# A fused decoder layer on one core: cross-attention queries as split f32r products, and a new order of work between the two attentions

## What was changed

x1T, the normed input turned, and M are each kept as a high f32r term and an f32r remainder, the remainder being one VectorE subtraction from PSUM for each of 4 tiles and 8 pairs. The query is six f32r products (hi.hi, hi.lo, lo.hi for each half of the 256 rows) in place of two f32 ones. The step of the chain at round 14 moves to 16, and its last steps (bu 7, am 8) go behind unit 0's scores. Units 0 and 1 are written out by hand on TensorE, ScalarE and VectorE, with the last group's product with the values and its sum, the last chain steps, M of pair 7 and tile 2's projection inside them. GpSimd scales unit 0 ahead of the last self-attention group. MT_sb takes the place of part of `lat`; group 7's turned maxima go to bank 5 and its sum to bank 7.

```diff
--- before.py
+++ after.py
@@ -64,8 +64,10 @@
         x1 = sb("x1", [P, NT, D])
-        x1T = sb("x1T", [P, 2, T])
-        M_sb = sb("M_sb", [P, 2, NPAIR, P])
+        x1T_hi = sb("x1T_hi", [P, 2, T], F32R)
+        x1T_lo = sb("x1T_lo", [P, 2, T], F32R)
+        M_hi = sb("M_hi", [P, 2, NPAIR, P], F32R)
+        M_lo = sb("M_lo", [P, 2, NPAIR, P], F32R)
         U_sb = sb("U_sb", [P, NPAIR, D])
...
@@ -88,13 +90,14 @@
         B_sb = sb("B_sb", [P, 2, DC], scope=early)
-        MT_sb = sb("MT_sb", [P, D], scope=early)
         rcp = sb("rcp", [P, 2, SEQ], scope=early)
...
         f2_sb = sb("f2_sb", [P, F2_N], scope=early)
         lat = sb("lat", [P, T], scope=early)
+        MT_sb = lat[:, 0:D]
         kvb_sb = sb("kvb_sb", [P, 4 * NKC, DC], scope=early)
...
@@ -191,6 +194,8 @@
         M_out = sem("M_out")
+        Mlo_out = sem("Mlo_out")
+        xTlo_sb = sem("xTlo_sb")
         U_out = sem("U_out")
...
@@ -248,7 +253,7 @@
         def chain_round(r):
...
-            return r if r < 14 else (None if r < 16 else r - 2)
+            return r if r < 14 else (14 if r == 16 else None)
...
         def _(sp):
@@ -354,12 +359,6 @@
             pool.dma_start(w2T[:].rearrange("p e h -> p (e h)"), w2).then_inc(ld_moe, 16)
-            g.memset(before[:], 1.0).then_inc(const2, 1)
-            pool.wait_ge(const2, 1)
-            g.affine_select(out=before[:], in_=before[:], pattern=[[1, NE], [-1, NE]], compare_op=ALU.is_gt, fill=0.0,
-                            base=0, channel_multiplier=0).then_inc(const2, 1)
-            attn_normed(7)
-            pool.wait_ge(cn_sb, 8)
             def normalised(n, qt):
...
@@ -388,6 +387,16 @@
                     normalised(n, 1)
+                if n == 0:
+                    attn_normed(7)
+                if n == 2:
+                    pool.wait_ge(cn_sb, 8)
+                    pool.wait_ge(U_out, NPAIR)
+                    g.memset(before[:], 1.0).then_inc(const2, 1)
+                    pool.wait_ge(const2, 1)
+                    g.affine_select(out=before[:], in_=before[:], pattern=[[1, NE], [-1, NE]], compare_op=ALU.is_gt,
+                                    fill=0.0, base=0, channel_multiplier=0).then_inc(const2, 1)
             for e in range(4, NE):
...
@@ -402,6 +411,14 @@
         def scaled_bank(q):
             return (3, 7)[q % 2] if q < NE else (7, 1)[q % 2]
+        def maxima_bank(i):
+            return 5 if i == 7 else 7
+        def sum_place(i):
+            return ps[:, 7 if i == NGRP - 1 else 4, SEQ:2 * SEQ]
         def query_bank(n):
...
@@ -502,9 +519,9 @@
                 if i == 7:
-                    pe.wait_ge(r_sb[0], 2)
+                    pe.wait_ge(U_out, 7)
                 for u in range(2):
-                    mm = pe.transpose(ps[:, 7, u * P:(u + 1) * P],
+                    mm = pe.transpose(ps[:, maxima_bank(i), u * P:(u + 1) * P],
                                       mpad[:, i % 2, u, :, :].rearrange("p h s -> p (h s)"), ident)
...
@@ -526,7 +543,7 @@
             def attn_sum(i):
...
                 pe.wait_ge(ct_sb, i + 1)
-                pe.matmul(ps[:, 4, SEQ:2 * SEQ], sel, CT[:, gg, b * SEQ:(b + 1) * SEQ], start=True, stop=True).then_inc(sum_ps, 1)
+                pe.matmul(sum_place(i), sel, CT[:, gg, b * SEQ:(b + 1) * SEQ], start=True, stop=True).then_inc(sum_ps, 1)
             def attn_proj(t):
...
@@ -535,7 +552,7 @@
                 if t == 2:
-                    pe.wait_ge(nT_sb[0], 2)
+                    pe.wait_ge(Mlo_out, NPAIR)
                 if t == 3:
...
@@ -591,7 +608,7 @@
                     if p >= 2:
-                        pe.wait_ge(M_out, p - 1)
+                        pe.wait_ge(Mlo_out, p - 1)
                     if p % 2 == 1:
...
@@ -599,6 +616,8 @@
                         pe.wait_ge(ld_wb[p // 2], 16)
+                    if p == NPAIR - 1:
+                        pe.wait_ge(qm_sb, NGRP)
                     mm = step_A(p)
...
@@ -607,6 +626,8 @@
                 pe.wait_ge(A_out, p + 1)
+                if p == NPAIR - 1:
+                    pe.wait_ge(xqlo_sb, 2)
                 if p >= 1:
...
@@ -625,7 +646,7 @@
             def last_M():
                 pe.wait_ge(MT_out, NPAIR)
-                pe.wait_ge(nT_sb[0], 2)
+                pe.wait_ge(rcp_sb, NGRP)
                 for cc in range(2):
...
@@ -655,7 +676,7 @@
                 if r == 2 * NGRP + 1:
-                    pe.wait_ge(nT_sb[0], 1)
+                    pe.wait_ge(xTlo_sb, 1)
                     normed_T(0, x1, 1, 7)
...
             def query(n):
@@ -663,18 +684,27 @@
                     pe.wait_ge(nT_sb[0], 2)
+                    pe.wait_ge(MT_out, NPAIR - 1)
+                    pe.wait_ge(A_out, NPAIR)
+                if n == 2:
                     pe.wait_ge(MT_out, NPAIR)
-                    pe.wait_ge(U_out, NPAIR)
+                if n == 0:
+                    pe.wait_ge(Mlo_out, NPAIR - 2)
+                    pe.wait_ge(xTlo_sb, 2)
                 if n == NPAIR - 1:
-                    pe.wait_ge(M_out, NPAIR)
+                    pe.wait_ge(Mlo_out, NPAIR)
                 if n == NPAIR:
                     pe.wait_ge(nT_sb[0], 4)
+                    pe.wait_ge(xTlo_sb, 4)
                 if n >= 2:
...
                     pe.wait_ge(ctxn_sb, n - 3)
+                terms = ((M_hi, x1T_hi), (M_hi, x1T_lo), (M_lo, x1T_hi))
                 for c in range(2):
-                    mm = pe.matmul(ps[:, query_bank(n), 0:SEQ], M_sb[:, c, p, :], x1T[:, c, b * SEQ:(b + 1) * SEQ], start=(c == 0), stop=(c == 1))
+                    for i, (m, x) in enumerate(terms):
+                        mm = pe.matmul(ps[:, query_bank(n), 0:SEQ], m[:, c, p, :], x[:, c, b * SEQ:(b + 1) * SEQ],
+                                       start=(c == 0 and i == 0), stop=(c == 1 and i == 2))
                 mm.then_inc(q_ps, 1)
...
             def xscores(n, qt):
@@ -703,7 +733,7 @@
                     if hh == 0:
-                        pe.wait_ge(rcp_sb, NGRP)
+                        pe.wait_ge(ct_sb, NGRP)
                     else:
...
@@ -735,7 +765,7 @@
                 if t == 0 and p == 0:
-                    pe.wait_ge(nT_sb[0], NT)
+                    pe.wait_ge(xTlo_sb, NT)
                 if t == 1 and p == 0:
...
@@ -818,13 +848,25 @@
             query(1)
-            for n in range(NUNIT):
+            xscores(0, 0)
+            xscores(0, 1)
+            attn_pv(NGRP - 1)
+            chain_bu(NPAIR - 1)
+            attn_sum(NGRP - 1)
+            chain_am(NPAIR)
+            xscores(1, 0)
+            probs_T(0, 0, 0)
+            probs_T(0, 0, 1)
+            xscores(1, 1)
+            last_M()
+            query(2)
+            probs_T(0, 1, 0)
+            probs_T(0, 1, 1)
+            attn_proj(2)
+            query(3)
+            for n in range(2, NUNIT):
                 for r in range(4):
-                    if n == 0 and r == 0:
-                        attn_pv(NGRP - 1)
-                    if n == 0 and r == 1:
-                        attn_sum(NGRP - 1)
-                        last_M()
                     if r == 0:
...
@@ -836,13 +878,13 @@
-                    if n in (2, 3) and r == 0:
-                        attn_proj(n)
+                    if n == 3 and r == 0:
+                        attn_proj(3)
                     if n == 5 and r in (1, 3):
...
                         else:
-                            pe.wait_ge(nT_sb[0], 3)
+                            pe.wait_ge(xTlo_sb, 3)
                         normed_T(0, x1, 2 + r // 2, 7)
...
@@ -955,12 +997,12 @@
                         act.wait_ge(bu_ps, p)
-                    a.activation(MT_sb[:], ps[:, 6, D:2 * D], ACT.Copy).then_inc(MT_out, 1)
+                    a.activation(MT_sb, ps[:, 6, D:2 * D], ACT.Copy).then_inc(MT_out, 1)
             def chain_bu(p):
...
                 if p >= 1:
-                    a.activation(M_sb[:, :, p - 1, :], ps[:, 6, D:2 * D].rearrange("p (c m) -> p c m", c=2),
+                    a.activation(M_hi[:, :, p - 1, :], ps[:, 6, D:2 * D].rearrange("p (c m) -> p c m", c=2),
                                  ACT.Copy).then_inc(M_out, 1)
...
@@ -987,7 +1029,7 @@
                 if r in (2 * NGRP, 2 * NGRP + 1):
-                    normed_T(0, x1T, r - 2 * NGRP, 7)
+                    normed_T(0, x1T_hi, r - 2 * NGRP, 7)
             def query_out(n):
...
@@ -1034,13 +1076,22 @@
             query_out(1)
-            for n in range(NUNIT):
-                if n == 0:
-                    attn_ct(NGRP - 1)
-                if n == 0:
-                    act.wait_ge(bu_ps, NPAIR + 1)
-                    a.activation(M_sb[:, :, NPAIR - 1, :], ps[:, 7, 0:D].rearrange("p (c m) -> p c m", c=2),
-                                 ACT.Copy).then_inc(M_out, 1)
+            xexp(0, 0)
+            attn_ct(NGRP - 1)
+            chain_bu(NPAIR - 1)
+            xexp(0, 1)
+            chain_am(NPAIR)
+            turned(0, 0)
+            xexp(1, 0)
```

(51 more changed lines are left out.)

## The computation

```python
def xattn(hidden_q, kv_c, Wq, w_kc_q, w_kc_kv, W_qr, W_kr, Wo):   # H = 16 heads
    q_hk = (hidden_q @ Wq.T).reshape(b, s, H, K)
    q_big = einsum('bshk,hkq->bshq', q_hk, w_kc_q)
    kv_rope = kv_c * cos[None] + _rotate_half(kv_c) * sin[None]
    q_r = einsum('bshq,hqr->bhsr', q_big, W_qr)
    k_r = einsum('bld,hdr->bhlr', kv_rope, W_kr)
    scores = einsum('bhsr,bhlr->bhsl', q_r, k_r)
    attn = softmax(scores, axis=-1)
    ctx_c = einsum('bhsl,bld->bhsd', attn, kv_rope)
    ctx_lat = einsum('bhsd,hkd->bshk', ctx_c, w_kc_kv)
    return ctx_lat.reshape(b, s, H * K) @ Wo.T

x = layernorm(x + self_attention(x))
x = layernorm(x + xattn(x, ctx_512, ...))
x = layernorm(x + moe(x))
```

## The kernel as it stood

| | |
|---|---|
| median of 3 runs | 238.9 us (238.66 to 252.04) |
| the profiled execution's own time | 239.55 us |
| span of the profile | 237.8 us |
| TensorE busy | 219.3 us, 92% |
| weight loads busy (beside TensorE) | 150.6 us, 63% |
| VectorE busy | 156.3 us, 66% |
| ScalarE busy | 122.5 us, 52% |
| GpSimd busy | 111.4 us, 47% |
| chain that ended last | TensorE 78%, VectorE 12%, ScalarE 3%, GpSimd 3%, issue 3% |
| granted TensorE clock, mean | 0.996 |

### One profiled run, no edit

The page is one execution under the profiler, slowest core; times in us unless marked ns, Lnnn a source line. Parts: engine busy times, 40 slices in busy tenths (PEclk is TensorE's granted clock), DMA queues, the critical chain, the costliest instruction groups (busy, mean ns, idle before and its releaser), DMA issues.

```text
span 237.8 us, 4644 instructions
## 1 busy us (share of the span) xinstructions
PE 219.3 (92%) x1728; PEld 150.6 (63%) x1730; DVE 156.3 (66%) x270; ACT 122.5 (52%) x298; POOL 111.4 (47%) x148
## 2 busy tenths in 40 slices
PE   7999999999899869999999999999999969967990
PEld 2755566556665547776776677767775647856770
DVE  2277476666753766659867777374989984458554
ACT  2514555665255563467666664651773462275580
POOL 4296950111220395746656666454563665216202
PEclk9999999999999999999999999999999999999998
DMA  6999700000002770000000000000000000000011
GB/s 228 420 403 407 310 3 0 3 1 3 1 3 68 124 145 0 3 0 0 0 4 0 3 0 3 1 0 3 0 0 0 4 0 3 0 0 0 3 45 44
DMA packets 4341, 13.28 MB, mean 56 GB/s; under 512 B 480, under 2 KB 992, under 8 KB 4192
## 3 DMA queue, kind: packets, MB, share of 16 engines
q1 hardware_dynamic: 3888, 10.90, 12.0%
q0 software_dynamic: 288, 1.57, 3.6%
q10 hardware_dynamic: 144, 0.52, 0.6%
HBM read 14.04 MB, written 0.52 MB: 61 GB/s over the span
## 4 chain that ended last, share of the span: by engine, by line
PE 78%; DVE 12%; ACT 3%; POOL 3%; issue 3%; POOLq 0%; DVEq 0%
PE ps L716 11%; PE ps L729 11%; PE ps L698 8%; PE ps L473 6%; PE ps L677 6%; PE ps L743 5%; PE ps L542 3%; PE ps L521 3%; PE ps L800 3%; PE ps L433 2%; DVE xmneg L1212 2%; DVE xs L1263 2%; PE ps L488 2%; PE ps L623 2%; PE ps L529 2%
## 5 line engine op out<-in xcount | busy, mean ns | idle before, releaser
L368 POOL TENSOR_TENSOR Pq<-Pq,xrcp 128x512 f32<-128x512 f32 x62 | 63.1, 1046 | 44.0 <-DVE xrcp L1226 43.8
L1002 ACT ACTIVATE Pq<-ps,xmneg 128x512 f32<-128x512 f32 x64 | 43.1, 691 | 4.5 <-DVE xmneg L1212 4.5
L716 PE MATMUL ps<-f_sb,Pq 128*128 128x128 f32 x256 | 35.4, 279 | 4.4 <-DVE probs L1221 2.8
L1212 DVE TENSOR_REDUCE xmneg<-ps 128x2 f32<-128x1024 f32 x32 | 37.5, 1215 | 2.6 <-PE ps L698 2.3
L1011 ACT ACTIVATE probs<-ps 128x512 f32<-128x512 f32 x32 | 19.4, 605 | 37.9 <-PE ps L716 37.9
L716 PEld LDWEIGHTS ps<-f_sb,Pq 128*128 128x128 f32 x256 | 27.8, 141 | 15.6 <-issue 11.1
L729 PE MATMUL ps<-probs,kv_dup 128*64 128x256 f32 x256 | 31.2, 385 | 0.1
L1221 DVE COPY probs<-ps 128x512 f32<-128x512 f32 x32 | 22.0, 687 | 13.5 <-PE ps L716 13.5
L942 ACT ACTIVATE probs<-ps 128x1024 f32<-128x1024 f32 x16 | 16.4, 1024 | 21.0 <-PE ps L488 21.0
L337 POOL TENSOR_TENSOR CN<-CT,rcp 128x256 f32<-128x256 f32 x8 | 5.8, 728 | 39.6 <-DVE rcp L1140 32.9
L1109 DVE TENSOR_REDUCE mpad<-ps 128x4 f32<-128x1024 f32 x16 | 19.4, 1210 | 7.3 <-PE ps L473 7.1
(11 more groups left out here) (133 smaller groups left out, 377.3 us busy)
## 6 DMA issues: line engine op xcount, KB each, us to landing
wu_sb<-in_wu SPq DMA_DIRECT2D x4, 640.0 KB, 11.4
wm_sb<-in_wm SPq DMA_DIRECT2D x4, 512.0 KB, 12.2
wb_sb<-in_wb SPq DMA_DIRECT2D x4, 384.0 KB, 10.3
wa_sb<-in_wa SPq DMA_DIRECT2D x4, 256.0 KB, 9.8
w13T<-in_w POOLq DMA_DIRECT2D x1, 1024.0 KB, 8.3
f_sb<-in_f ACTq DMA_DIRECT2D x1, 512.0 KB, 4.7
kvb_sb<-in_kvb SPq DMA_DIRECT2D x1, 512.0 KB, 7.7
x_nat<-in_x_rows SPq DMA_DIRECT2D x1, 512.0 KB, 15.6
```

The costliest lines, as they stand in the source:

```text
L368: g.tensor_tensor(Pq[:, n % 2, qt, hh, :], Pq[:, n % 2, qt, hh, :], xrcp[:, n % 2, qt, hh:hh + 1].broadcast_to([P, LK]), ALU.mult).then_in ...
L716: mm = pe.transpose(ps[:, 4 + hh, kc * P:(kc + 1) * P], Pq[:, n % 2, qt, hh, kc * P:(kc + 1) * P], ident)
L1002: a.activation(Pq[:, n % 2, qt, hh, :], ps[:, 2 * qt + hh, :], ACT.Exp, bias=xmneg[:, n % 2, qt, hh:hh + 1], accum_out=xsums[:, n % 2, qt, ...
L1212: v.tensor_reduce(xmneg[:, n % 2, qt, :], ps[:, 2 * qt:2 * qt + 2, :], AX.X, ALU.max, negate=True).then_inc(xmax_sb, 1)
```

## Measured

New time over old: 0.9822, so faster.

The changed kernel takes 234.55 us (median of 6, 234.40 to 235.11) against 238.95 us: a ratio of 0.9822, 95% interval 0.9809 to 0.9836. That is 4.4 us less, where 5.8 was forecast, and 1.45 us above the forecast of 233.1, inside its range of 230.8 to 236.3. The gain is 1.8%, so what came is the case "within 2%", which had been given 0.28, and not "faster by over 2%", which had 0.69. Ratios leave out slow executions, such as the one of 252.04 us of the kernel before; medians and ranges take in all.

The account below looks back on a forecast made before the run. TensorE was taken to set the time from about 92 us to the last cross-attention unit, starving in the hand-over before; 238.9 - 3.8 (queries) - 2.5 (hand-over) = 232.6, plus half a microsecond for stalls: 233.1 us, range 230.8 to 236.3.

Parts of the forecast that it names:

- within 2%: Whole kernel: the outcome that its time stays within 2% of the kernel before; chance 0.28.
- faster by over 2%: Whole kernel: the outcome that its time falls by more than 2%; chance 0.69.
- the term for the queries: Cross units on TensorE: six f32r products take 0.72 us instead of 0.96, 0.24 less in each of 16 units, 3.8 us.
- The added VectorE work: VectorE: 12 subtractions of about 0.42 us have room; in the attention rounds M's fit behind ScalarE's copies.
- The hand-over: Between the two attentions: TensorE's work stays the same, only idle time goes, some 2.5 us of 4 over four gaps.
- The steps named: Hand-over: chain step 7, last M product, tile 2's projection behind scores; queries about 2 us earlier, GpSimd 4 to 5.
- New stalls: Cross units: half a microsecond allowed for new stalls where a unit shortens from 6.4 to 6.1 us.
- The rival for the other side: Queries: f32r weight loads not hidden behind 256 columns, 0.17 us a product, queries save nothing; 236.5 us; no separate chance given.

Follow-up runs that it names:

- the whole block moved: Changed kernel with VectorE's 1.75 us last-group reciprocal ahead of unit 0's small one and GpSimd's product of that group ahead of unit 0's scaling: 239.09 us, ratio 0.9976.

## Review

### Why the total fell inside its range and the term for the queries failed

**Main cause.** The kernel is 4.4 us faster for two reasons. The hand-over between the two attentions is 2.7 us shorter, because VectorE and GpSimd serve the first cross unit ahead of the last self-attention group, so that TensorE waits less. And from there on a query takes TensorE 0.15 us less in most cross units (1.6 us). Run by themselves, the new order with f32 queries took 236.68 us and the split queries in the old order 237.53, both beside 239.24 us for the kernel before.

**The queries: expected 3.8 us, measured 1.6.** This was the step that failed. The term was 0.24 us a unit (0.96 us from a query's start to the scores', less six products at 0.12) times 16 units. Both factors were too large.

The price. The 0.96 us holds some 0.09 us that belong to the scores. The kernel before shows it in a unit in which another product stands between the two (TensorE's timeline, start and duration in us):

```profile
152.87 1.03 PE L677 MATMUL ps<-x1T,M_sb 128*128 128x256 f32 x4
153.74 1.03 PE L743 MATMUL ps<-U_sb,ctxn 128*128 128x256 f32 x4
154.69 0.50 PE L698 MATMUL ps<-kvT_hi,Qhi 64*128 64x512 f32 x2
```

The query takes 0.87 us to the next start, and the product of the same shape behind it takes 0.95, because the scores follow. After the change the six starts are 0.12 us apart, as forecast, apart from a first step of 0.21; but the transposes ahead shrink from 0.93 to 0.84 us, and the scores still start 0.21 us after the last of the six. From the eight transposes' start to the scores' it was 1.89 us and is 1.74 (138.35 to 140.09): 0.15 us, close to 0.87 less 0.71. The rows before:

```profile
142.87 1.09 PE L716 MATMUL ps<-f_sb,Pq 128*128 128x128 f32 x8
143.80 1.03 PE L677 MATMUL ps<-x1T,M_sb 128*128 128x256 f32 x4
144.76 0.50 PE L698 MATMUL ps<-kvT_hi,Qhi 64*128 64x512 f32 x2
```

Why the scores cost that 0.09 us at their start was not tried; they are the first products on halves of the array's rows.
The Trainium skill, page "FP8 and Floating Point Precision", section "TensorE Precision Notes", has a true fp32 product as four passes (high and low parts with each other). The trace fits: two f32 products of 256 columns take 0.87 us, 0.435 each, about four times the 0.118 us of one f32r product of the same size. By the page the change is eight passes to six, which at an eighth of 0.87 us each gives an estimate of 0.22 us; at the measured 0.118 us a product the difference is 0.16, and 0.15 was measured.

The count. Four of the 16 queries lie in the hand-over, where TensorE waits for others: with the new order the hand-over took 32.25 us with f32 queries and 32.30 with split ones. There the split queries took 0.56 us off TensorE's busy time and added 0.61 us of waiting. The other 12 lie one each in the next 12 steps from unit to unit: 11 of these steps are 0.14 to 0.17 us shorter, the last one 0.02, and why that one gains so little isn't shown, as TensorE is busy all through it in both kernels. The two steps behind these hold no query. One of them is 0.16 us longer (6.90 us for 6.74), so that the last three steps come to minus 0.13; there VectorE is the engine with the most work, 6.47 us of the 6.90, and TensorE waits for its copies. Busy times of the changed kernel, 181 to 189 us:

```profile
181.00:189.00 8.00, 6.13 (x48) 3.99 (x46) 7.61 (x14) 4.14 (x11) 4.58 (x5) 1.00 0.00 1
```

VectorE has 7.61 of 8 us, TensorE 6.13; the kernel before has the same 7.61 in its matching stretch, 186 to 194 us.

**The added VectorE work was free in the self-attention, as forecast.** A subtraction takes 0.36 to 0.43 us. In the self-attention rounds that hold six of M's eight subtractions, from a score product ahead of the first to the first projection, both kernels take 38.76 us (20.32 to 59.08, 19.57 to 58.33). Only in the hand-over did one have a price: the wait of 0.52 us for M's low term, where 0.23 us stood without it.

**The hand-over: expected 2.5 us, measured 2.7.** The forecast had TensorE's work unchanged and only idle time going, 2.5 us of 4. TensorE's idle time there was 3.88 us; with the new order and f32 queries it is 1.69, 2.19 less, and its busy time falls by another 0.54 (31.10 to 30.56) for the same products. Most of that is in unit 0's sixteen transposes. Before, they ran in four groups with a wait for GpSimd ahead of each, and a group after which TensorE runs dry is counted to the full end of its last product. So the size came out partly by luck: 0.5 us of the 2.7 is no idle time, and the waits of 0.6 us that the low terms add there were in no term of the sum.

The steps named held. The queries start at 72.36 us for 75.25, of which 0.75 is the two executions' different start: 2.1 us, forecast 2. GpSimd begins unit 0 at 78.88 for 84.07: 5.2 us, 4.4 without that start; forecast 4 to 5. Tile 2's projection stood behind the first scores in both kernels. That GpSimd's early start is needed was shown: with only the small reciprocal put back behind the large one GpSimd began at 82.00 us, TensorE waited 1.26 us for it, and the kernel took 237.96 us; with only GpSimd's product of the last self-attention group put back ahead of unit 0's scaling TensorE waited 1.92 us and the kernel took 240.27 (239.0 without its three slowest executions). In the traces these cost 3.3 and 3.5 us of hand-over, more than the 2.7 that the whole order gave, as the clock fell too; the waiting alone is 1.6 and 1.9 us of it, and the kernel before, at a granted clock of 1.00 there, had no such fall. Taking the chain step out from ahead of the queries, which the forecast listed beside it, mattered little: put back, it took 0.1 us more in the trace, as ScalarE's exponentials had TensorE waiting there in any case.

**New stalls: 0.5 us allowed.** There are three, all in the hand-over: 0.66 us ahead of a product with the values (for VectorE's large reciprocal), 0.76 us ahead of the first scores (for Qlo, the query's low term, behind another large reciprocal) and 0.52 us for M's low term. They replace larger ones, and the 2.7 us is net of them. In the units of 6.4 us that the allowance was made for, now 6.23, none arose: TensorE is busy for all of 98 to 118 us.

**The rival for the other side** held that f32r weight loads of 128 columns would show behind products of only 256 columns, at 0.17 us a product. The steps of 0.12 us refute it; the queries lost part of their gain in other ways. Its time was added up as 236.5 us, where 238.9 less 2.5 is 236.4.

### What to carry to other kernels

Price a product by the step to the next product of its own kind, not to whatever follows: here the step from a query into the scores held 0.09 us that no change of the query could save, beside the 0.15 us a unit that it did save. Multiply by the units in which that engine is the one that sets the time, not by all of them; windows at the start, the middle and the end of a stage tell which those are. Where two stages meet, look for the small operation (here 0.17 us) that stands behind a large one (1.75 us) and feeds another engine; putting it back behind cost 3.3 us of the hand-over, and putting 1.3 us of TensorE's work back cost 0.1. One such place is left: ahead of the first scores Qlo stands behind a reciprocal of 1.76 us, and what moving it would give was not tried.

### What the runs showed of the hardware

A wait of TensorE could cost more than its length, through the clock. With one line moved on VectorE TensorE idled 1.26 us and then 0.37, and the granted clock went from 1.00 to 0.50, from 2.4 to 1.2 GHz, until about 88 us: 1.6 us of added waiting became 3.3 us. With one line moved on GpSimd the wait was 1.92 us and the loss 3.5 us; with the whole block moved 2.29 us and 4.5 us. The length of a wait alone doesn't tell: in the hand-over of the kernel before waits of 1.04, 0.29 and 0.49 us and three of 0.37 left the clock at 1.00, and in the changed kernel and in the kernel before a wait of 1.81 and 1.82 us late in the cross-attention left the profile's clock at 1.00, while in the kernel with the split queries alone, behind the same wait of 1.81 us, it fell to 0.50 (0.75 on average in 188 to 192 us), and the two cross units there took 1.5 us longer. The kernels with such waits also scattered, from 237.81 to 241.58 us in one case, where the changed kernel stayed within 0.71 us.
The Trainium skill, page "TensorE: Matmul & The Clock Gate", section "What's actually happening", has the throttled clock as the default that activity lifts, with the two levels 1.2 and 2.4 GHz alone. The stretches agree with those levels: 1.00 and 0.50, and values between them only where the clock changed within the stretch.
